# The transposition of a head's low parts by DMA, whole or in two halves

**Trace summary.** The page is one execution under the profiler, slowest core; times in us unless marked ns, Lnnn a source line. Parts: engine busy times, 40 slices in busy tenths (PEclk is TensorE's granted clock), DMA queues, the critical chain, the costliest instruction groups (busy, mean ns, idle before and its releaser), DMA issues.

```text
span 449.9 us, 10247 instructions
## 1 busy us (share of the span) xinstructions
PE 431.4 (96%) x3895; PEld 308.2 (69%) x3895; DVE 395.2 (88%) x946; ACT 340.9 (76%) x439; POOL 327.7 (73%) x208
## 2 busy tenths in 40 slices
PE   4799999999999999999999999999999999999987
PEld 4765566667777776677777777676677767778766
DVE  3858899989999999999999789998899999998784
ACT  2377846898678798987788989879877895778463
POOL 1145667777777898877799998768897999899310
PEclk9789999999999999999999999999999999999999
DMA  8905998999999999999999999999999999997000
GB/s 266 384 11 101 183 180 162 189 171 155 195 177 182 177 160 201 202 200 196 199 209 201 184 204 200 202 190 193 218 199 201 186 212 199 199 186 131 1 2 26
DMA packets 274705, 79.12 MB, mean 176 GB/s; under 512 B 265359, under 2 KB 272352, under 8 KB 274272
## 3 DMA queue, kind: packets, MB, share of 16 engines
q1 hardware_dynamic: 272656, 76.36, 93.2%
q10 hardware_dynamic: 2000, 2.10, 1.5%
HBM read 11.60 MB, written 0.26 MB: 26 GB/s over the span
## 4 chain that ended last, share of the span: by engine, by line
PE 64%; DVE 17%; DMA 7%; POOL 4%; ACT 3%; issue 3%; SPq 0%; DVEq 0%; POOLq 0%; ACTq 0%
PE ps L1348 62%; DVE mx L937 6%; DMA ring<-pl 5%; POOL pl L382 3%; DMA cx<-in_ctx 2%; ACT pw L554 1%; DVE cx L930 1%; PE ps L1446 1%; ACT ph L563 1%; DVE cs L915 1%; DVE ql L872 1%; DVE qh L870 1%; PE ps L1392 1%; DVE y L973 1%; DVE den L965 1%
## 5 line engine op out<-in xcount | busy, mean ns | idle before, releaser
L382 POOL TENSOR_TENSOR pl<-pw,ph 128x1024 f16<-128x1024 f32 x128 | 271.5, 2143 | 72.3 <-ACT ph L563 57.5
L1348 PE MATMUL ps<-ring,cs 128*128 128x128 f16 (+1 forms) x2112 | 189.6, 243 | 1.9 <-DMA ring<-pl 1.2
L554 ACT ACTIVATE pw<-ps,negm 128x1024 f32<-128x1024 f32 x128 | 135.6, 1111 | 67.8 <-DVE negm L941 67.6
L1348 PEld LDWEIGHTS ps<-ring,cs 128*128 128x128 f16 x2112 | 162.9, 98 | 28.1 <-DMA ring<-pl 1.6
L937 DVE TENSOR_REDUCE mx<-ps 128x1 f32<-128x1024 f32 x128 | 153.9, 1221 | 11.4 <-PE ps L1348 8.0
L1348 PE MATMUL ps<-cs,qh 128*128 128x512 f16 x512 | 141.8, 379 | 0.5 <-ACT pw L554 0.4
L563 ACT ACTIVATE ph<-pw 128x1024 f16<-128x1024 f32 x128 | 128.1, 1055 | 1.8 <-DMA ring<-ph 1.8
L1348 PEld LDWEIGHTS ps<-cs,qh 128*128 128x128 f16 x512 | 49.2, 98 | 51.3 <-issue 4.2
L1348 PE MATMUL ps<-cs,ql 128*128 128x512 f16 x256 | 76.1, 379 | 0.0
L1348 PEld LDWEIGHTS ps<-cs,ql 128*128 128x128 f16 x256 | 25.0, 98 | 30.2
L1348 PE MATMUL ps<-wvo,osb 128*128 128x129 f32 x128 | 28.4, 303 | 0.3 <-DVE osb L958 0.3
(11 more groups left out here) (235 smaller groups left out, 407.9 us busy)
## 6 DMA issues: line engine op xcount, KB each, us to landing
cx<-in_ctx SPq DMA_DIRECT2D x3, 1024.0 KB, 11.8
cx<-in_w SPq DMA_DIRECT2D x8, 256.0 KB, 3.4
cs<-in_w SPq DMA_DIRECT2D x8, 256.0 KB, 3.5
cx<-in_ctx SPq DMA_DIRECT2D x2, 512.0 KB, 9.9
cs<-in_Wkv ACTq DMA_DIRECT2D x2, 512.0 KB, 9.9
ring<-ph SPq DMA_TRANSPOSE x64, 4.8
ring<-pl SPq DMA_TRANSPOSE x63, 4.7
cs<-in_Wo ACTq DMA_DIRECT2D x1, 512.0 KB, 13.2
```

Of the source, the lines that this page charges most:

```text
L382: G.tensor_tensor(pl[:, i % 2, keys], pw[:, unit % 4, :], ph[:, i % 2, keys], ALU.subtract).then_inc(S("pl_ready"), 1)
L554: A.activation(pw[:, unit % 4, :], region(unit), ACT.Exp, bias=negm[:, i:i + 1]).then_inc(S("p32_ready"), 1)
L1348: return T.matmul(o, a, b_, start=start, stop=stop, **k)
```

**Old kernel.**

| | before |
|---|---|
| time, median of 3 runs (lowest to highest) | 448.96 us (446.56 to 450.26) |
| time of the profiled execution | 451.69 us |
| its span | 449.9 us |
| TensorE (PE) busy | 431.4 us, 96% |
| VectorE (DVE) busy | 395.2 us, 88% |
| ScalarE (ACT) busy | 340.9 us, 76% |
| GpSimd (POOL) busy | 327.7 us, 73% |
| queue q1, which SyncE's DMAs use | 272656 packets, 76.36 MB, 93.2% of 16 engines' span |
| transpositions of high and low parts | 64 and 63, median to landing 4.8 and 4.7 us |

**Computes.**

```python
# x: (4, 128, 128), context: (4, 2048, 128); h, d = 16, 64
q = xn @ Wq
kv = cn @ Wkv
k, v = jnp.split(kv, 2, axis=-1)
...
# a null key and value is put ahead of the 2048 of the context
sim = jnp.einsum('bhid,bhjd->bhij', q * scale, k)
sim = jnp.where(mfull, sim, max_neg)
attn = jax.nn.softmax(sim, axis=-1)
out = jnp.einsum('bhij,bhjd->bhid', attn, v)
out = out.transpose(0, 2, 1, 3).reshape(b, n, h * d)
out = out @ Wo
return _ln(out, lno_s, lno_b)
```

**Patch.** SyncE issues two transpositions for a head's low parts, of 1024 keys each. The first waits for GpSimd's first half, the second for its second half. The semaphore that counts them grows by 32 for a head where it grew by 16, and the two places that wait for it, in GpSimd's and TensorE's programs, wait for the doubled counts.

```diff
             def turn_lo(i):
-                sp.wait_ge(S("pl_ready"), 2 * i + 2)
-                sp.dma_start_transpose(pT[:, i % 3, 1], pl[:, i % 2, :]).then_inc(S(f"plT{i % 2}"), 16)
+
+                for half in range(2):
+                    sp.wait_ge(S("pl_ready"), 2 * i + half + 1)
+                    sp.dma_start_transpose(pT[:, i % 3, 1, 8 * half:8 * half + 8],
+                                           pl[:, i % 2, half * UK:(half + 1) * UK]).then_inc(S(f"plT{i % 2}"), 16)
...
                 if i >= 2:
-                    gp.wait_ge(S(f"plT{i % 2}"), 16 * (i // 2))
+                    gp.wait_ge(S(f"plT{i % 2}"), 32 * (i // 2))
...
                 if h < NHEADS - 1:
-                    pe.wait_ge(S(f"plT{h % 2}"), 16 * (h // 2 + 1))
+                    pe.wait_ge(S(f"plT{h % 2}"), 32 * (h // 2 + 1))
```

**Effect.** The kernel now needs 1.8% more time.

| | before | after |
|---|---|---|
| time, median of 4 runs each (lowest to highest) | 449.39 us (446.56 to 450.26) | 457.31 us (455.33 to 459.4) |
| ratio, after to before | | 1.0179, interval 1.0131 to 1.0226 |
| span of the profiled execution | 449.9 us | 453.6 us |
| mean granted clock of TensorE in it | 0.988 | 1.0 |
| TensorE, busy from 220 to 380 us | 158.90 us of 160 | 153.72 us of 160 |

The kernel became 1.8% slower. The two spans differ by less, 3.7 us. The execution profiled before, with 451.69 us, lies above its median and started late: its granted clock was 0.76 between 15 and 36 us, where after it was 1.00, and the third maximum of the scores came at 36.2 us instead of 33.2. The one profiled after is the fastest of its four runs, 455.33 us.

What follows compares the result with a forecast made beforehand. The prediction took TensorE to bound the kernel from the fourth head to the last, and counted only 0.5 us gained at the end: 448.96 - 0.5 = 448.5 us, between 445.5 and 456.

Steps and rivals of the forecast that it cites:

- TensorE is the limit where the change acts: Fourth head to last: TensorE is the limit, busy 39.48 of 40 us in 300:340 and 39.90 in 260:300.
- the first half can leave 2.1 us earlier: In each head, the low parts' first half can leave about 2.1 us earlier, when GpSimd is done with it.
- the second half leaves when the whole one left: In each head, the low parts' second half leaves when the whole transposition left, but is half as large.
- GpSimd gets its buffer back sooner: Fourth head to last: GpSimd, which waited nine times, 14.5 us in all, gets its low-part buffer back sooner; no gain counted.
- TensorE does not feel GpSimd's hand-over while it is full: Fourth head to last: TensorE does not feel GpSimd's earlier buffer return while it is full; no gain counted.
- The whole forecast gain, 0.5 us, was to come from the end: At head 62, at most 0.81 us of TensorE idling goes; 0.5 us counted, as what follows waits on other engines.
- the last half was to land 1 us sooner than the last whole transposition: At head 62, with half the data behind the last issue, the landing was estimated 1 us sooner.
- The queue: SyncE's queue: issues fill the 5.9 us head; contention adds 12 us, giving 461 us; slower by over 1%: chance 0.22.
- a half was priced like the shortest whole one: On SyncE's queue, a half costs 1.67 us; two halves plus a high-part issue of 2.56 make 5.9 us per head.
- the loss was put at 0.2 us per head: Contention on SyncE's queue: say 0.2 us per head, adding 12 us over 60 heads.

**Why the prediction was wrong.**

It forecast 448.5 us, a gain of 0.5 us, in a range of 445.5 to 456. Measured were 457.31 us against 449.39, a ratio of 1.0179 (1.0131 to 1.0226).

The main cause: the split puts one more DMA per head on SyncE's queue, each DMA there holds the queue for a time that has a floor whatever its size, and in the kernel before the queue was almost never free. In heads 30 to 59 of that kernel an issue was in progress 96% of the time (loads of weights included), and for 58 of the 60 transpositions the data to be transposed was ready before the issue ahead had ended. The shortest transposition of 1024 keys took 1.23 us to issue, one of 2048 keys 1.67, so two halves (2.7 us by their medians) took about half a microsecond more than one whole (2.2). In heads 6 to 59 the transpositions' issues rose from 5.10 to 5.50 us of a head, and the head from 5.83 to 5.96 us, which makes 7 us over these 54 heads.

Three changed kernels show that it is the extra issue and neither the early start nor more work for the DMA engines. With both halves held back until GpSimd was done with both, the kernel took 458.43 us against 448.8. With the whole transposition kept and one DMA of 4 bytes added per head, 0.44 us on the queue, it took 458.95 us against 448.51; with two, 470.93. The small DMAs add no work to the DMA engines that could account for it. Splitting the low parts into quarters gave 600.4 us.

The length of an issue is not all its own price. In the kernel before, between 200 and 390 us, the issue of a transposition ended on average 0.11 us after the DMA ahead of it on the queue had landed (66 issues, standard deviation 0.30 us), and it was the longer the later that landing came (correlation 0.91). So what the medians of 2.2 and 2.6 us have above the shortest 1.67 looks like waiting for the DMA ahead; no run tests this. It fits with the part of the time that gave way when something else stood on the queue: with one small DMA per head, 0.54 us on average, the two transpositions' issues fell from 5.10 to 4.95 us, and a head grew by 0.2 us only, to 6.05.

Point by point:

- That TensorE is the limit where the change acts was right for the kernel before: with the second half of the low parts' transposition left out the kernel took 448.41 us, against 448.8. A faster hand-over of the low parts had nothing to win there.
- That the first half can leave 2.1 us earlier was right as a permission and empty as an effect. In heads 30 to 59 the first half left before GpSimd's second half was done in 13% of the heads; in the others SyncE was still issuing what stood ahead of it. With both halves held back the kernel took 458.43 us, like the changed one.
- That the second half leaves when the whole one left is the step that failed. It has the first half's issue ahead of it. From GpSimd's end to the start of the last issue of a head's low parts went 1.52 us before and 3.35 after; from there to the landing it took 5.11 us and 3.83 (means of heads 30 to 59). The half lands 1.28 us sooner and starts 1.83 us later, so GpSimd gets its buffer back 0.55 us later, not sooner.
- That GpSimd gets its buffer back sooner, and that TensorE does not feel GpSimd's hand-over while it is full, failed with it. GpSimd has two buffers for the low parts, and its waits for one rose from 14.5 us to 25.7 between 60 and 400 us. ScalarE's waits for the buffer of the high parts rose from 1.8 to 8.9 us, TensorE's matmuls waited 4.0 us for low parts where they had waited 0.4, and TensorE's busy time between 220 and 380 us fell from 158.90 to 153.72 us.
- The whole forecast gain, 0.5 us, was to come from the end, where the last half was to land 1 us sooner than the last whole transposition. It was the right size where it was meant: TensorE's idle time before the last low parts fell from 0.81 to 0.34 us. The way there was partly luck. The landing came 1.05 us sooner after its issue (3.42 us after it, where it was 4.47), as estimated without a measured half, but the issue itself left 0.62 us after GpSimd's end where it had left after 0.03, behind the first half's; that left 0.46 us. It didn't reach the total: from there to the end of the span it took 39.1 us (453.6 - 414.55) where it had taken 38.6 (449.9 - 411.29).
- The queue was named as the way to a slower kernel, with 461 us and a chance of 0.22 for any loss of over 1%, and this is what happened. There a half was priced like the shortest whole one, 1.67 us, and its median was 1.34; the loss was put at 0.2 us per head, and the heads 6 to 59 became longer by 0.13 us (5.96 - 5.83). So this rival had the mechanism right and was given too small a chance. The rows read beforehand pointed to it: by their medians the two transpositions' issues took 4.8 us of a head of 5.9, and GpSimd had waited for the low parts' buffer nine times. What they did not show was the price of a half.

The Trainium skill, "DMA: Bandwidth & Descriptors", under the rules for kernel authors, advises to coalesce many small transfers into one large one; the runs agree in the order of whole, halves, quarters: 449, 457 and 600 us, though even a quarter, 128 partitions x 512 keys of two bytes or 128 KB, is larger than the 64 KB that the rule names. The same page, in its anatomy of one DMA (told there for the path from GpSimd), says that the fixed cost is mostly completion and not setup. For the transpositions here, on another path, the issue weighs more than that suggests: a transposition holds SyncE's queue for 1.23 us even with 128 keys. In the kernel before, transpositions landed a median of 4.8 us after their issue and yet followed one another every 2.9 us (two in a head of 5.83), so completions overlap, while issues stand one behind the other.

What stays open: where within the issue the 1.23 us go, what makes issues longer than their shortest, why the loss begins only at 220 us, and why the split into 1920 and 128 keys cost as much as it did (493.12 us, 3.9 us of issuing for the low parts of a head where the shortest issues add up to 2.8).

**What to carry to other kernels.**

Add up, per round of the loop, how long the issuing queue is held by its DMAs, and set it against the length of the round. Here it was held for nine tenths of the time, and one more DMA per round cost time even at 4 bytes. Take the price of an issue from the shortest ones: the typical ones can hold waiting too. An earlier start for a part of the data is worth something only if the queue is free at that moment; look at what stands ahead of it in issue order. And the engine that is the limit can come to wait for data when the queue that feeds it fills up, although its own waits showed next to nothing while the queue still had slack.

**What the runs showed that was not expected.**

- A transposition's issue has a floor. The shortest took 1.23 us for 1024 keys, 1.26 for 512 and 1.23 for 128, against 1.53 for 1920 and 1.52 to 1.69 for 2048, high parts included, depending on the kernel. So the shortest issue grows with size above 1024 keys and not below.
- A plain DMA of 4 bytes holds the queue for 0.44 us (median) and cost 10.4 / 63 = 0.17 us of kernel time each on this nearly full queue; a second one per head cost 12.0 / 63 = 0.19 us (470.93 - 458.95).
- The loss sets in late: up to 220 us TensorE was as full as before (39.85 of 40 us between 180 and 220), and idled 1.1 to 2 us in each 40 from there to 380.
